# A token tower with attention and a tree feed-forward layer: other trees by gathered leaf rows, first passes in turn, steps of the tree stage reordered

**Trace summary.** How to read it: one execution, slowest core, us unless ns; L and a number is a source line. 1 busy time by engine, 2 the same in 40 slices (tenths; PEclk the granted TensorE clock), 3 DMA queues, 4 the chain that set the end, 5 groups by cost and what they waited for, 6 DMA issues and landing times. The chain is left out here.

```text
span 1129.5 us, 28488 instructions
## 1 busy us (share of the span) xinstructions
PE 979.1 (87%) x10976; PEld 855.0 (76%) x11008; DVE 750.3 (66%) x1516; ACT 656.8 (58%) x1768; POOL 314.9 (28%) x336
## 2 busy tenths in 40 slices
PE   2998988998979999899998988968888888888886
PEld 1776787797978988789887877857777676677765
DVE  3788865676656766557755666766667676677666
ACT  1456777776676775667757646743545454453633
POOL 6775000021212212122121221252415233242522
PEclk9998979999999999899998988989989998999999
DMA  5497690645436454364463371442525333342523
GB/s 182 122 250 235 210 234 30 144 75 139 94 80 158 78 131 102 81 148 89 115 121 78 99 197 57 77 136 71 147 77 143 89 104 112 98 125 83 140 84 103
DMA packets 105953, 136.62 MB, mean 121 GB/s; under 512 B 11608, under 2 KB 89840, under 8 KB 105712
## 3 DMA queue, kind: packets, MB, share of 16 engines
q0 software_dynamic: 20736, 63.21, 23.8%
q1 hardware_dynamic: 85104, 71.84, 23.0%
HBM read 97.18 MB, written 37.75 MB: 119 GB/s over the span
## 5 line engine op out<-in xcount | busy, mean ns | idle before, releaser
L801 ACT ACTIVATE probs<-ps,neg_max 128x128 f32<-128x128 f32 (+1 forms) x512 | 234.5, 525 | 39.1 <-DVE neg_max L1052 32.6
L1052 DVE TENSOR_REDUCE neg_max<-ps 128x2 f32<-128x512 f32 (+1 forms) x192 | 133.1, 694 | 117.8 <-PE ps L1393 116.8
L659 POOL DMA_INDIRECT leaf_rows<-leaf,leaf_at x128 | 131.8, 1030 | 227.4 <-DVE leaf_at L1192 188.0
L1361 PE MATMUL ps<-q_stack,r_stack 97*128 97x64 bf16 x1536 | 117.2, 235 | 17.8 <-DVE att_b L1064 8.6
L801 ACT ACTIVATION_READ_ACCUMULATOR probs<-ps,neg_max 128x1 f32 x512 | 128.2, 258 | 0.0
L1403 PE MATMUL ps<-ident,probs 128*128 128x128 f32 x768 | 122.4, 284 | 2.1 <-ACT probs L801 2.1
L904 ACT ACTIVATE acts<-ps,small 128x512 f32<-128x512 f32 x96 | 62.1, 680 | 99.3 <-DVE right L1187 46.6
L1361 PEld LDWEIGHTS ps<-q_stack,r_stack 97*128 97x128 bf16 x1536 | 99.0, 113 | 25.6 <-ACT att_b L813 15.6
L1586 PE MATMUL ps<-wo_hi,m_hi 128*128 128x256 f32 x384 | 116.6, 304 | 0.6 <-DVE m_lo L1178 0.6
L1586 PE MATMUL ps<-wo_lo,m_hi 128*128 128x256 f32 x384 | 111.9, 291 | 0.0
L1586 PE MATMUL ps<-wo_hi,m_lo 128*128 128x256 f32 x384 | 111.7, 291 | 0.0
(11 more groups left out here) (135 smaller groups left out, 2194.5 us busy)
## 6 DMA issues: line engine op xcount, KB each, us to landing
qk_d<-parts SPq DMA_DIRECT2D x32, 384.0 KB, 3.5
q_stack<-qk_d SPq DMA_DIRECT2D x48, 256.0 KB, 5.9
k_stack<-qk_d SPq DMA_DIRECT2D x192, 64.0 KB, 2.8
k_stack<-qk_d SPq DMA_DIRECT2D x48, 128.0 KB, 4.8
h_d<-h_new SPq DMA_DIRECT2D x8, 512.0 KB, 3.6
v_d<-v_out SPq DMA_DIRECT2D x8, 512.0 KB, 4.9
v_in<-v_d SPq DMA_DIRECT2D x8, 512.0 KB, 5.3
y_d<-y1s POOLq DMA_DIRECT2D x32, 128.0 KB, 4.0
```

The costliest lines, as they stand in the source:

```text
L659: pool.indirect_dma_start(leaf_rows[r][:, i, :], None, leaf, off).then_inc(leaf_loaded[r], 16)
L801: ins = nc.scalar.activation(pr[:, cols], sc[:, cols], ACT.Exp, bias=neg_max[:, x:x + 1], accum_out=sums[par][:, x // XB, x % XB:x % XB + 1])
L1052: nc.vector.tensor_reduce(neg_max[:, s * XP[par]:(s + 1) * XP[par]], ps[:, 2 + s % 2, :].rearrange("p (x s) -> p x s", x=XP[par]), AX.X, A ...
L1361: ins = nc.tensor.matmul(ps[:, a_bank(g, k), i * XS:(i + 1) * XS], r_stack[:, T - 1 - u:T - 1 - u + P], q_stack[par][:, :, t, :], start=Tr ...
```

**Old kernel.**

- profiled execution: 1131.35 us, span 1129.5 us
- TensorE matmul busy: 979.1 us (87%)
- VectorE busy: 750.3 us (66%)
- ScalarE busy: 656.8 us (58%)
- GpSimd busy: 314.9 us (28%)
- stretch 780 to 860 us: TensorE, VectorE, ScalarE busy: 68.31, 55.02, 36.26 of 80 us
- stretch 860 to 940 us: the same: 65.82, 53.97, 37.40 of 80 us
- mean granted TensorE clock of the span: 0.947 of full speed

**Computes.**

```python
h = weight[x] + einsum(lora_A[x], lora_B) * scale        # 16 x 256 tokens, 256 features
h = h + attention(layernorm(h))                           # 16 heads, relative keys and values, causal
x = layernorm(h).reshape(4096, 256)
logits = x @ W_in.T + b_in                                # 8 trees of 255 nodes, depth 7
decisions = (logits > 0).reshape(B, PAR, N_NODES)
acts = silu(logits).reshape(B, PAR, N_NODES)
current, dmap = zeros((B, PAR)), one_hot(0)
for d in range(DEPTH):                                    # the path from the root to a leaf
    moves = take_along_axis(decisions, current)
    current = (current - (2 ** d - 1)) * 2 + moves + 2 ** (d + 1) - 1
    dmap = dmap + one_hot(current)
out = h + (acts * dmap).reshape(B, WIDTH) @ W_out.T       # only nodes on the path count
```

**Modification.** Half 1 is gathered for trees 1, 2, 3 and 4 in place of 1, 2, 4 and 5, so that tree 3 has one computed half and tree 5 two. TensorE computes half 0 of tree 0, half 0 of tree 1 and then half 1 of tree 0, ahead of the first `reach`. ScalarE rounds each half right behind its silu. VectorE adds the gathered rows of a tree before it makes the low parts of that iteration. In the last tail of the attention stage GpSimd's first leaf gather stands between the moves of the values and their sum, and the third comes ahead of the load of rows.

```diff
--- before.py
+++ after.py
@@ -40,7 +40,7 @@
 EPS = 1e-5
 PAR, DEPTH = 8, 7
 WT = 2 * PAR
-LEAVES = (1, 2, 4, 5)
+LEAVES = (1, 2, 3, 4)
 LT = len(LEAVES)
 KEPT = [2 * p + m for p in range(PAR) for m in range(2) if m == 0 or p not in LEAVES]
 NT = len(KEPT)
@@ -665,20 +665,22 @@
                         gather_leaf(g, r)
 
             def last_tail(g, half, par):
+                move_values(g, half, par)
+                gather_leaf(0, 0)
                 sum_values(g, half, par)
-                gather_leaf(0, 0)
                 gather_leaf(0, 1)
+                gather_leaf(0, 2)
                 load_rows(g, half, par)
-                gather_leaf(0, 2)
                 gather_leaf(0, 3)
                 add_rows(g, half, par)
 
             def tail(g, half, par):
+                move_values(g, half, par)
                 sum_values(g, half, par)
                 load_rows(g, half, par)
                 add_rows(g, half, par)
 
-            def sum_values(g, half, par):
+            def move_values(g, half, par):
                 pool.wait_ge(y1_copied, 4 * (g + 1))
                 apart(pool, pool_waited)
                 for q in range(4):
@@ -697,6 +699,8 @@
                 pool.wait_ge(y2_stored, 64 * (g + 1))
                 apart(pool, pool_waited)
                 pool.dma_start(y2c[:], y2_d[bass.ds(g, 1)].rearrange("o (m e) h t -> (o e h) m t", m=CM)).then_inc(yc_loaded, 16)
+
+            def sum_values(g, half, par):
                 pool.wait_ge(yc_loaded, 32 * (g + 1))
                 nc.gpsimd.tensor_tensor(y1c[:], y1c[:], y2c[:], ALU.add).then_inc(y_summed, 1)
 
@@ -903,13 +907,13 @@
                     need(act, lo_ready, NT * old + tile(q, halves(q) - 1) + 1)
                     nc.scalar.activation(acts[p % 2][m][:], ps[:, tree_bank(p, m), :], ACT.Silu,
                                          bias=small[:, 8 + 2 * p + m:9 + 2 * p + m]).then_inc(acts_ready, 1)
-
-            def high(g, p):
-
-                for m in range(halves(p)):
-                    act.wait_ge(acts_ready, NT * g + tile(p, m) + 1)
-                    need(act, ffn_full, PAR * g + p - 1)
-                    nc.scalar.activation(m_hi[p % 2][m][:], acts[p % 2][m][:], ACT.Copy).then_inc(hi_ready, 1)
+                    high(g, p, m)
+
+            def high(g, p, m):
+
+                act.wait_ge(acts_ready, NT * g + tile(p, m) + 1)
+                need(act, ffn_full, PAR * g + p - 1)
+                nc.scalar.activation(m_hi[p % 2][m][:], acts[p % 2][m][:], ACT.Copy).then_inc(hi_ready, 1)
 
             def weights(p):
 
@@ -927,7 +931,6 @@
                     if first(g) and p in TAIL_YT_AT:
                         tail_yt(G - 1, TAIL_YT_AT.index(p))
                     silus(g, p)
-                    high(g, p)
                     if p == PAR - 1 and following:
                         copy_x3(g + 1, 1 - par)
                     if p - 2 in LEAVES:
@@ -1166,7 +1169,7 @@
 
             def decide(g, p):
                 old, q = tenant(g, p)
-                dve.wait_ge(logit_full, NT * g + tile(p, 0) + 1)
+                dve.wait_ge(logit_full, NT * g + (p if p <= 1 else tile(p, 0)) + 1)
                 need(dve, reach_full, NT * old + tile(q, halves(q) - 1) + 1)
                 b = small[:, 8 + 2 * p:9 + 2 * p]
                 nc.vector.tensor_scalar(dec[p % 2][:], ps[:, tree_bank(p, 0), :], b, 0.0, ALU.add, ALU.is_gt).then_inc(dec_ready, 1)
@@ -1232,10 +1235,10 @@
                         decide(g, p)
                     if p - 1 in LEAVES and not early:
                         index(g, p - 1)
+                    if p - 4 in LEAVES:
+                        leaf_add(g, par, p - 4)
                     if 1 <= p <= PAR and not early:
                         low(g, p - 1)
-                    if p - 4 in LEAVES:
-                        leaf_add(g, par, p - 4)
                     if p == (9 if first(g) else 8) and following:
                         low_x3(g + 1, 1 - par)
                     if p - 3 in LEAVES:
@@ -1556,15 +1559,18 @@
 
             def logits(g, par, p):
                 for m in range(halves(p)):
-                    bank_free(g, p, m)
-                    if first(g) and m == 0:
-                        pe.wait_ge(wi_split, p + 1)
-                    w = tile(p, m) * P
-                    terms = [(a, b, k) for k in range(CM) for a, b in ((wi_hi, x_hi), (wi_lo, x_hi), (wi_hi, x_lo))]
-                    for n, (a, b, k) in enumerate(terms):
-                        ins = nc.tensor.matmul(ps[:, tree_bank(p, m), :], a[:, k, w:w + P], b[par][:, k, :], start=(n == 0),
-                                               stop=False, skip_group_check=True)
-                    ins.then_inc(logit_full, 1)
+                    half_logits(g, par, p, m)
+
+            def half_logits(g, par, p, m):
+                bank_free(g, p, m)
+                if first(g) and m == 0:
+                    pe.wait_ge(wi_split, p + 1)
+                w = tile(p, m) * P
+                terms = [(a, b, k) for k in range(CM) for a, b in ((wi_hi, x_hi), (wi_lo, x_hi), (wi_hi, x_lo))]
+                for n, (a, b, k) in enumerate(terms):
+                    ins = nc.tensor.matmul(ps[:, tree_bank(p, m), :], a[:, k, w:w + P], b[par][:, k, :], start=(n == 0),
+                                           stop=False, skip_group_check=True)
+                ins.then_inc(logit_full, 1)
 
             def reach(g, p):
                 if first(g) and p == 0:
@@ -1597,7 +1603,11 @@
                             for n, at_tree in enumerate(at_trees):
                                 if at_tree == p:
                                     step(G - 1, n)
-                    if p < PAR:
+                    if p == 0:
+                        half_logits(g, par, 0, 0)
+                        half_logits(g, par, 1, 0)
+                        half_logits(g, par, 0, 1)
+                    elif 2 <= p < PAR:
                         logits(g, par, p)
                     if p == (9 if first(g) else 8) and following:
                         if first(g):
```

**Effect.** Run time stayed within half a per cent, down by 0.45%.

The changed kernel takes 1126.03 us (median of 20 runs, 1123.55 to 1132.78) against 1132.50 us for the kernel before (20 runs). The ratio is 0.9955, with a 95% interval of 0.9939 to 0.9971: 5 us faster by the ratio, 6.5 us by the medians. The time lies outside the range of 1090 to 1122 us.

What follows compares the result with a forecast made beforehand. TensorE was taken to bound the tree stage, with gaps waiting for decisions and turns. About 3 us kept in each of 7 groups and some 4 us in the last make 25 us: 1105 us, range 1090 to 1122 us.

Steps and rivals of the forecast that it cites:

- 25 us of gain: Whole kernel: 7 groups times 3 us, and some 4 us in the last group, whose end loses its leaf work.
- Both decision waits go nearly whole: Group's start: TensorE's first and second waits for decisions, near 3.7 us a group, were expected to vanish almost entirely.
- the final sum would follow the input's low part at once: Group's end on VectorE: with tree 4 the last gathered one, no leaf work stands between low part and final sum.
- about 3.5 us: Group's start: how much earlier the first decision can be ready once leaf work no longer precedes the final sum.
- The give-back: Middle of a group: denser VectorE work at trees 3 and 4 lengthens turn waits, costing 0.5 to 1 us a group.
- the low parts of the last trees come hardly earlier: Late trees of a group on VectorE: their low parts gain almost no time; no separate size given.
- The rival that I named: Crowded VectorE middle costs some 5 us a group against 3.7 gained, ending near 1140 us; slower by over 0.5%: 0.04.
- The half of tree 1 put ahead: Group's start: gives TensorE another 1.40 us of work to cover the first decision wait and takes the second too.
- the gap of up to 2.58 us: VectorE's wait for the rounded silu, which the leaf addition of 1.67 us was expected to fill.
- 3 us a group for everything: Each group: the net gain kept, about 3 us, after giving back 0.5 to 1 us.
- The matmul work is unchanged: TensorE, whole kernel: the change was said to leave its matmul work as it was; no time change was counted.

**Why the prediction was wrong.**

**The outcome and its cause.** 25 us of gain were forecast, 1105 us; the kernel took 1126.03 us, 0.45% less than before. Three parts of the change pull in different directions: the additions of gathered rows ahead of the low parts, the choice of gathered trees, and the first passes of a group, with half a tree put ahead. The leaf additions put ahead of the low parts bring 2.7%: alone in the kernel before they make it 1105.3 us, where that kernel took 1138.07 us beside it (ratio 0.9734, interval 0.9670 to 0.9799). The other two parts give most of it back. With trees 1, 2, 4 and 5 gathered again the changed kernel has the ratio 0.9829 in place of 0.9955, with the first passes in the old order 0.9878, and with both undone 0.9735, all that the additions bring. So the main cause of the small gain is that the choice of trees and the order of the first passes cost 2.2% together: undone one at a time they give back 1.3% and 0.8%. The largest piece of that cost is one wait, of TensorE for tree 7's low parts, 2.4 us a group; with both orders kept and only the leaf work of tree 4 moved out of its way, the ratio is 0.9753. Rounding by half and the moved gathers change nothing that shows within 0.8%.

**"Both decision waits go nearly whole" came true, but the final sum did not follow the input's low part at once.** TensorE waited 21.5 us for decisions in six groups before and not at all after, and 3.0 us for the input's low part went too: 4.1 us a group. The step that failed was the next one, that the final sum would follow the input's low part at once. It began 2.4 us after that part was made, because it adds the output of tree 7, and TensorE could not finish that: it stood 2.4 us in each group for tree 7's low parts. So the first decision began only 1.5 us earlier than before, counted from the start of the input's low part, where about 3.5 us were forecast; TensorE did not wait for it also because TensorE, late with tree 7, began the next group's passes 2.1 us later (3.3 us behind that start, where it was 1.3 us before). The leaf work that was taken from the start of a group had gone ahead of tree 7. ScalarE reached the silu of tree 7 only behind the leaf silu of tree 4, which waits for VectorE's dot products: products until 1017.1 us, silus from 1018.0 us, although their input was being finished at 1013.7 us; in between ScalarE stood 2.14 us for the products. That this is the cause, and not VectorE's amount of work, is shown by one move: with tree 4's leaf silu and addition put behind tree 7's silu and low parts, the wait vanished, the first decision began the forecast 3.5 us earlier, and the kernel took 1102.17 us, with nearly the same VectorE work in six groups (203.7 us against 205.0). The Trainium skill, "TensorE: Matmul & The Clock Gate", under "Architectural detail", calls the queues of ScalarE and VectorE strict FIFO; the trace agrees, as tree 7's silu, ready near 1014 us, began only at 1018 us behind the leaf silu.

**The give-back was mis-sized.** I had set 0.5 to 1 us a group for the crowded middle. Measured were (14.5 + 3.9 + 0.8) / 6 = 3.2 us a group: tree 7's low parts, silus of ScalarE that free PSUM banks, and turns. I had even written that the low parts of the last trees come hardly earlier, but not set against it that TensorE, freed of 4.1 us of waits a group, would ask for them sooner. The rival that I named, a middle that gives the whole gain back (5 us a group) by longer waits for turns, was nearer in size, but its path was not the one: the waits for turns grew by 0.8 us in six groups.

**The half of tree 1 put ahead was counted as cover, and is a cost with these trees.** It makes both halves of tree 0 ready only after three passes of 1.4 us, so tree 0's silus, its low parts and, behind them on VectorE, the turns of tree 1 come later; TensorE waits 1.7 us for these and 0.4 us for a free bank. With the first passes in the old order those waits went, 0.9 us of decision wait a group came back, and the kernel took 1113.17 us.

**The one part that pays had no term of its own in the sum.** I saw the gap of up to 2.58 us in front of the low parts and the addition of 1.67 us that fits into it, and booked it against the crowding. Alone it shortens six groups by 287.96 - 263.51 = 24.5 us in one trace each, 4.1 us a group, where I kept 3 us a group for everything. With the additions behind again the changed kernel takes 1167.13 us, 3.5% over the kernel before: the new choice of trees needs that order far more, since trees 5 to 7 all pass through a round of the two engines (dot products on VectorE, leaf silu and tree silu on ScalarE, low part on VectorE), 7.1 us long in that order and 5.55 us in the other.

**"The matmul work is unchanged" was true of the count and not of the time.** In six groups TensorE was busy 246.0 us before, 246.3 us after, and 235.6 us with the additions alone, where the mean granted clock was 0.98 in place of 0.94. This did not make the prediction wrong, as the change left the clock at 0.95, but it added 6 to 12 us in six groups to what the shorter waits of the better kernels brought.

**What to carry to other kernels.**

When work is moved off the start of a loop, look at what it now stands in front of on each in-order engine: the wait it caused may only change its place. Follow the round of two engines that wait for each other (here products, silu, silu, low part) and ask of each step whether it has to be inside; a step that fits into the gap of a wait should be tried by itself first. And a change of several orders is worth taking apart even when it wins: here one part alone brought nearly six times what the whole did.

**What the runs showed of the hardware.**

Where waits of TensorE fell, more than their length was gained, but not in a fixed proportion. With the additions alone, waits fell by 13.2 us in six groups and the busy time of the same number of matmuls by 10.4 us, as the granted clock rose from 0.94 to 0.98. With tree 4's leaf work behind tree 7 they fell, against the changed kernel, by 12.4 and 5.6 us. Nor does the length of a wait fix what follows it. Windows of the changed kernel through the wait for tree 7's low parts (columns as in the section on the result):

```profile
1018.00:1020.00 2.00, 0.00 (x0) 0.00 (x0) 1.96 (x5) 1.86 (x5) 0.00 (x0) 1.00 0.00 0
...
1022.00:1023.00 1.00, 1.00 (x7) 1.00 (x6) 0.72 (x1) 0.00 (x0) 0.00 (x0) 0.50 0.00 0
```

And of the same wait in the kernel with the first passes in the old order:

```profile
1009.00:1010.70 1.70, 0.00 (x0) 0.00 (x0) 1.70 (x4) 1.59 (x3) 0.00 (x0) 1.00 0.00 0
1010.70:1012.00 1.30, 1.24 (x10) 1.24 (x11) 0.80 (x3) 1.16 (x2) 0.00 (x0) 1.00 0.00 0
```

Both waits are 2.4 us long. Behind the first the output matmuls ran at 0.50 of the clock, the 1.2 GHz level, until about 1024 us; behind the second at full clock. The Trainium skill, "TensorE: Matmul & The Clock Gate", under "HAM oscillation", describes a kernel whose matmuls start at the low clock behind each of its waits for data, all of them longer than these. The first trace shows that behind a wait of 2.4 us, the second full clock behind one as long, and what decides between them no run here shows. Since there is one trace of each kernel, how much of a difference in busy time would repeat from run to run stays open; the time by the medians, which fell by more than the waits (32.8 us with the additions alone, where 13.2 us in six groups are 17.6 us in eight), speaks for a part of it.
